# A macaron block of two expert layers and windowed attention: tiles turned by TensorE in place of DMA transposes

**Profile.** The page is one execution under the profiler, slowest core; times in us unless marked ns, Lnnn a source line. Parts: engine busy times, 40 slices in busy tenths (PEclk is TensorE's granted clock), DMA queues, the critical chain, the costliest instruction groups (busy, mean ns, idle before and its releaser), DMA issues.

```text
span 3031.8 us, 52059 instructions; the slowest of 8 cores (2975.9 to 3031.8 us)
## 1 busy us (share of the span) xinstructions
PE 1965.7 (65%) x15168; PEld 1096.0 (36%) x15168; DVE 1702.1 (56%) x4078; ACT 1071.3 (35%) x3169; POOL 415.3 (14%) x366
## 2 busy tenths in 40 slices
PE   0000000999279898988988898898988503856564
PEld 0000000444145555555555555555555201322221
DVE  2233332333238888888888888888887600423333
ACT  3232221000036565556665656565656300000000
POOL 1111111000111111111111111111110010111111
PEclk9999999999689999999999999999999656978887
DMA  8767675666847667666776667876665399999999
GB/s 177 180 164 180 164 176 115 139 154 150 164 104 131 142 144 149 128 141 142 150 144 137 138 137 150 142 138 142 131 135 116 91 155 157 215 195 232 239 211 241
DMA packets 834463, 472.66 MB, mean 156 GB/s; under 512 B 750610, under 2 KB 750740, under 8 KB 829460
## 3 DMA queue, kind: packets, MB, share of 16 engines
q1 hardware_dynamic: 775316, 285.01, 50.9%
q0 software_dynamic: 29216, 113.54, 17.3%
q10 hardware_dynamic: 29664, 70.79, 7.2%
HBM read 210.50 MB, written 121.11 MB: 109 GB/s over the span
## 4 chain that ended last, share of the span: by engine, by line
PE 42%; DMA 21%; DVE 11%; DVEq 9%; issue 5%; ACT 5%; another core or an unknown queue 4%; SPq 2%; ACTq 1%; POOL 0%; POOLq 0%
PE PS L388 13%; PE PS L443 9%; PE PS L456 8%; DMA xa<-x 6%; DMA xsT<-xs 6%; PE PS L449 4%; DVEq L658 3%; DVE mv L514 3%; PE PS L424 3%; DVEq L516 3%; PE PS L416 3%; DVE nmin L638 2%; PE PS L470 2%; DMA yg<-ys,slot 2%
## 5 line engine op out<-in xcount | busy, mean ns | idle before, releaser
L388 PE MATMUL PS<-wk,xsT 128*128 x2272 | 549.2, 406 | 307.6 <-DMA wk<-ew 130.1
L772 ACT ACTIVATE p<-PS,nmin 128x384 bf16<-128x384 f32 (+1 forms) x1024 | 572.8, 565 | 396.7 <-DVE nmin L638 391.0
L443 PE MATMUL PS<-xnT,wqk 128*128 128x256 bf16 x4096 | 511.9, 281 | 76.2 <-DMA xnT<-xn 76.2
L638 DVE TENSOR_REDUCE nmin<-PS 128x2 f32<-128x768 f32 (+1 forms) x512 | 468.4, 916 | 106.3 <-PE PS L424 102.7
L443 PEld LDWEIGHTS PS<-xnT,wqk 128*128 128x128 bf16 x4096 | 409.5, 101 | 138.6 <-issue 77.1
L388 PEld LDWEIGHTS PS<-wk,xsT 128*128 128x128 bf16 x2272 | 234.6, 103 | 621.5 <-issue 396.5
L623 DVE TENSOR_TENSOR yst<-PS,eb_sb 128x512 bf16<-128x512 f32 x284 | 182.9, 686 | 473.0 <-PE PS L388 322.1
L736 ACT ACTIVATE lnv<-mva,cf_sb 128x1 f32<-128x1 f32 x192 | 55.7, 290 | 811.6 <-DVE mva L518 811.6
L354 PE MATMUL PS<-rw_sb,xnaT 128*128 128x8 bf16 x512 | 22.7, 168 | 475.6 <-DMA xnaT<-xna 475.6
L649 DVE TENSOR_SCALAR p<-p,rec 128x384 bf16<-128x384 bf16 (+1 forms) x1024 | 312.8, 368 | 20.9 <-issue 1.3
L449 PE MATMUL PS<-wv,xnT 128*128 128x512 bf16 x1024 | 242.9, 380 | 19.6 <-ACT vtok L784 18.7
(11 more groups left out here) (84 smaller groups left out, 1806.4 us busy)
## 6 DMA issues: line engine op xcount, KB each, us to landing
ys<-yst ACTq DMA_DIRECT2D x142, 256.0 KB
xa<-x SPq DMA_DIRECT2D x64, 512.0 KB, 5.7
wk<-ew POOLq DMA_DIRECT2D x32, 1024.0 KB, 17.6
xb<-x SPq DMA_DIRECT2D x64, 512.0 KB, 4.7
y<-yo ACTq DMA_DIRECT2D x64, 512.0 KB
x<-x SPq DMA_DIRECT2D x64, 256.0 KB, 2.4
x2c<-x SPq DMA_DIRECT2D x64, 256.0 KB
eb_sb<-eb POOLq DMA_DIRECT2D x4, 1024.0 KB, 73.3
```

Of the source, the lines that this page charges most:

```text
L388: m = t.matmul(bank(k, 2 * (n % 3) + half), k.xsT[:, n % 3, kk, :], aps[2 * kk + half], start=(kk == 0), stop=(kk == KC - 1))
L443: m = t.matmul(bank(k, out, 256 * a, 256), k.wqk[:, kk, 128 * (f0 + a):128 * (f0 + a + 1)], k.xnT[:, g % 2, kk, :], start=(kk == 0), stop= ...
L638: v.tensor_reduce(k.nmin[:, u % 4, 2 * pair:2 * pair + 2], bass.AP(k.ps, 1024 * pair, [[4096, 128], [512, 2], [1, w]]), axis=AX.X, op=ALU. ...
L772: a.activation(k.p[:, u % 4, w * h:w * (h + 1)], bank(k, h, 0, w), AF.Exp, bias=k.nmin[:, u % 4, h:h + 1], scale=-1.0, accum_out=k.sums[:, ...
```

**Timings so far.**

| | before |
|---|---|
| time, median of 3 runs | 3058.66 us (3043.34 to 3061.77) |
| profiled execution: time | 3034.0 us |
| its span on the slowest core | 3031.8 us |
| TensorE busy | 1965.7 us (65%) |
| VectorE busy | 1702.1 us (56%) |
| ScalarE busy | 1071.3 us (35%) |
| GpSimd busy | 415.3 us (14%) |
| queue q1 (with the transposes) | 775316 packets, 285.01 MB, 50.9% of 16 engines' span |
| routing / first experts / attention / second experts begin at | 0 / 530 / about 870 / 2420 us |

**Reference program.**

```python
def ffn(x):                       # 8 experts, the best one for each token
    logits = xt @ router_w + router_b
    gate, idx = max(softmax(logits)), argmax(softmax(logits))
    return gate[:, None] * (xt @ expert_w[idx] + expert_b[idx])

def attn(x):                      # 16 heads of 64; each block of 128 queries sees 3 blocks of keys
    q, k, v = split(x @ w_qkv)
    scores = q @ kw.T * scale     # 128 x 384 per block and head, masked to |distance| <= 128
    return softmax(scores) @ vw @ w_proj + b_proj

x = x + 0.5 * ffn(layernorm(x))
x = x + attn(layernorm(x))
x = x + 0.5 * ffn(layernorm(x))
```

**Patch.** All DMA transposes go. xna and the pages are turned by TensorE's transpose into PSUM and copied out by ScalarE; pages are loaded plainly into xpg. p, xn2 and xn3 are turned by products with the identity, as further units ("t", "t2", "t3") in the order of units; logits and ranks of the second routing become units too ("lg", "rk"). Units share three banks in place of two; half of the turned tiles are copied out by VectorE, half by ScalarE. p is scaled on GpSimd. The routing's small operations on VectorE, in attention, are spread over steps in parts. The loads of x in routing have five buffers (three), xna has twelve (eight). In the first expert stage the bf16 expert weights are copied to DRAM, and these copies are loaded again from the last steps of attention on. The second expert stage scatters each token's number and gate to its slot, gathers x2 by slot, adds gate x (product + bias), and scatters the rows of y to their place straight from the page; before, ys was stored, gathered by block and combined.

```diff
-U0, U1 = -20, 4 * NBLK + 16
+TURN = 2
+R_XA = 5
+R_XNA = 12
+U0, U1 = -20, 4 * NBLK + 27
...
+        old = u - TURN
+        if 0 <= old < 4 * NBLK:
+            out += [(u, 0, "t", (old, 0)), (u, 0, "t", (old, 1))]
         if 0 <= g < NBLK // 2:
-            out.append((u, "qk", (g, j)))
...
+            out.append((u, 0, "qk", (g, j)))
+        for kind, half, at in (("t2", 0, -18), ("t2", 1, -17), ("t3", 0, 11), ("t3", 1, 12)):
...
+        if 0 <= old < 4 * NBLK:
+            out += [(u, 1, "t", (old, 2)), (u, 1, "t", (old, 3))]
...
+def by_dve(kind, which):
+
+    return kind in ("proj", "lg", "rk") or kind in ("t", "t2", "t3") and which[1] % 2 == 0
...
+NUNIT = 3
+
+
+def unit_bank(i):
+    return 5 + i % NUNIT
...
+    def turn_page(n):
+        q.landed(k.s_xpg, n)
+        q.wait_ge(k.s_pge, n - 1)
+        for kk in range(KC):
+            at = 1024 * (6 + n % 2) + 128 * kk
+            m = t.transpose(k.pt[:, at:at + 128], k.xpg[:, n % 3, 128 * kk:128 * kk + 128], k.cb[:, 256:384])
+        m.then_inc(k.s_pgT, 1)
...
     def unit(i):
...
+        if i >= NUNIT:
+            unit_out(q, k, i - NUNIT)
+        if kind == "t":
+            old, h = which
+            n = len(chunks_of(old // 4))
+            q.wait_ge(k.s_pn, old + 1)
+            for j in range(n):
+                at = 128 * (h * n + j)
+                m = t.matmul(bank(k, out, 128 * j, 128), k.p[:, old % 4, at:at + 128], ident, start=True, stop=True)
...
     def pv(u):
...
-        q.landed(k.s_pT, u)
+        for h in range(4):
+            unit_out(q, k, UNIT_AT["t", (u, h)])
...
+    def gated_bias(i):
...
+        for half in range(2):
+            h = slice(512 * half, 512 * half + 512)
+            m = v.scalar_tensor_tensor(k.z[:, i % 3, h], aps[half], k.mt[:, i, 1:2], k.x2g[:, i % 4, h],
+                                       op0=ALU.mult, op1=ALU.add)
...
+    def finish(i):
...
+            v.scalar_tensor_tensor(k.yo[:, i % 3, h], bank(k, 2 * (n % 3) + half), k.mt[:, i, 1:2], k.z[:, i % 3, h],
+                                   op0=ALU.mult, op1=ALU.add).then_inc(k.s_bias, 1)
...
     def recip(u):
         q.wait_ge(k.s_e, 4 * u + 4)
-        v.reciprocal(k.rec[:, u % 4, :], k.sums[:, u % 4, :])
-        v.drain()
-        w = 128 * len(chunks_of(u // 4))
-        for h in range(4):
-            x = k.p[:, u % 4, w * h:w * (h + 1)]
-            m = v.tensor_scalar(x, x, k.rec[:, u % 4, h:h + 1], None, op0=ALU.mult)
-        m.then_inc(k.s_pn, 1)
+        q.wait_ge(k.s_pn, u - 3)
+        v.reciprocal(k.rec[:, u % 4, :], k.sums[:, u % 4, :]).then_inc(k.s_rc, 1)
+        if route_part(u + 1, "P"):
+            v.drain()
...
+    def norm_p(u):
+        w = 128 * len(chunks_of(u // 4))
+        q.wait_ge(k.s_rc, u + 1)
+        for h in range(4):
+            x = k.p[:, u % 4, w * h:w * (h + 1)]
+            m = p.tensor_scalar(x, x, k.rec[:, u % 4, h:h + 1], 1.0, op0=ALU.mult, op1=ALU.mult)
+        m.then_inc(k.s_pn, 1)
...
+        if u == 4 * NBLK - 12:
+            unit_done(q, k, "qk", (NBLK // 2 - 1, 7))
+            weights_again(range(0, 7))
...
-        y.dma_start_transpose(k.xsT[:, n % 3, :, :], k.xs_d[128 * i:128 * i + 128, :]).then_inc(k.s_xsT[n % 3], 16)
+        q.wait_ge(k.s_pgT, n - 2)
+        y.dma_start(k.xpg[:, n % 3, :], k.xs_d[128 * i:128 * i + 128, :]).then_inc(k.s_xpg[n % 3], 16)
...
-        y.dma_start_transpose(k.pT[:, u % 4, 0:4 * n, :], k.p[:, u % 4, 0:512 * n]).then_inc(k.s_pT[u % 4], 16)
```

More of the change, by code:

```diff
@@ new lines, in fill_units @@
+        if (u - 29) % 16 == 0 and 0 <= (u - 29) // 16 < NBAT:
+            out.append((u, 1, "rk", (NBAT + (u - 29) // 16, 0)))
+        if (u - 13) % 4 == 0 and 0 <= (u - 13) // 4 < NBLK:
+            out.append((u, 1, "lg", ((u - 13) // 4, 0)))
+        if 0 <= old < 4 * NBLK:
+            out += [(u, 1, "t", (old, 2)), (u, 1, "t", (old, 3))]
+        if 0 <= g < NBLK // 2 and j in (1, 2, 5, 6):
+            i = (1, 2, 5, 6).index(j)
+            out.append((u, 1, "v", (2 * g + i // 2, i % 2)))
@@ L48, in fill_units @@
         for half, at in ((0, LAG + 4), (1, LAG + 5)):
             if (u - at) % 4 == 0 and 0 <= (u - at) // 4 < NBLK:
-                out.append((u, "proj", ((u - at) // 4, half)))
+                out.append((u, 1, "proj", ((u - at) // 4, half)))
     return out
+def by_dve(kind, which):
+    return kind in ("proj", "lg", "rk") or kind in ("t", "t2", "t3") and which[1] % 2 == 0
 UNITS = fill_units()
-UNIT_AT = {(kind, which): i for i, (_, kind, which) in enumerate(UNITS)}
+PARTS = {p: i for i, p in enumerate(
+    [(26, "P"), (27, "P"), (28, "P"), (28, "X"), (28, "Y"), (30, "P"), (31, "P"), (32, "P"), (32, "X"), (32, "Y"),
+     (33, "P"), (33, "X"), (33, "Y"), (34, "P"), (35, "P"), (36, "P"), (36, "X")])}
@@ L56 @@
+UNIT_AT = {(kind, which): i for i, (_, _, kind, which) in enumerate(UNITS)}
 BY_ACT = [0]
 BY_DVE = [0]
[L58 to L67, removed]
+for _u, _at, _kind, _w in UNITS:
+    BY_ACT.append(BY_ACT[-1] + (not by_dve(_kind, _w)))
+    BY_DVE.append(BY_DVE[-1] + by_dve(_kind, _w))
@@ L70 @@
+STEP_UNITS = {(u, at): [] for u in range(U0, U1) for at in range(2)}
+for _i, _x in enumerate(UNITS):
+    STEP_UNITS[_x[0], _x[1]].append(_i)
+NUNIT = 3
+def unit_bank(i):
+    return 5 + i % NUNIT
 class Queue:
@@ L214, in build_nc @@
     k.aT = sb("aT", [128, 2, KC, 128], BF16)
+    k.xn2 = sb("xn2", [128, 2, DM], BF16)
     k.x1 = sb("x1", [128, 8, DM], BF16)
@@ L225, in build_nc @@
     k.ps = ps.__enter__()
+    drop(len(held) - 1)
+    pt = nc.psum_tensor("PT", [128, 8192], BF16)
+    held.append(pt)
+    k.pt = pt.__enter__()
     k.s_c = sems("const", 5)
@@ L295, in logit_cols @@
 def logit_cols(m):
-    return 512 * (m % 2 if m < NBAT else 7)
+    return 512 * (m % 2)
 def rank_cols(m):
[L300 to L320, removed]
+    return 512 * (2 + m % 2)
+GROUPS = [(0, 8), (8, 40), (40, NPAGE)]
 class ExpertOffsets:
@@ L427, in unit @@
     def unit(i):
[L428 to L435, removed]
+        _, _, kind, which = UNITS[i]
+        out = unit_bank(i)
+        ident = k.cb[:, 256:384]
+        if i >= NUNIT:
[7 more added lines that the diff above has]
+                m = t.matmul(bank(k, out, 128 * j, 128), k.p[:, old % 4, at:at + 128], ident, start=True, stop=True)
+        elif kind == "t2":
+            b, half = which
+            q.wait_ge(k.s_xn[1], b + 1)
+            for j in range(4):
+                at = 512 * half + 128 * j
+                m = t.matmul(bank(k, out, 128 * j, 128), k.xn2[:, b % 2, at:at + 128], ident, start=True, stop=True)
+        elif kind == "t3":
+            b, half = which
+            q.wait_ge(k.s_xn[2], b + 1)
+            for j in range(4):
+                at = 512 * half + 128 * j
+                m = t.matmul(bank(k, out, 128 * j, 128), k.xn3[:, b % 8, at:at + 128], ident, start=True, stop=True)
+        elif kind == "lg":
+            b = which[0]
+            for half in range(2):
+                unit_out(q, k, UNIT_AT["t3", (b, half)])
+            m = logits(b, k.xn3T[:, b % 2, :, :], 512 * out)
+        elif kind == "rk":
+            m = ranks(which[0], 512 * out)
+        elif kind == "qk":
             g, j = which
@@ L438, in unit @@
             for blk in (2 * g, 2 * g + 1):
-                q.landed(k.s_x2T, blk)
+                for half in range(2):
+                    unit_out(q, k, UNIT_AT["t2", (blk, half)])
             q.landed(k.s_wb[j % 2:j % 2 + 1], 0)
@@ L476, in tensor_program, with turn_xa @@
         q.landed(k.s_c[i:i + 1], 0)
-    for b in range(NBLK + 3):
-        if b < NBLK:
[L479 to L482, removed]
+    def turn_xa(b):
+        q.wait_ge(k.s_xn[0], b + 1)
+        q.wait_ge(k.s_xe, b - 1)
+        for kk in range(KC):
+            at = 1024 * (4 + b % 2) + 128 * kk
+            m = t.transpose(k.pt[:, at:at + 128], k.xna[:, b % R_XNA, 128 * kk:128 * kk + 128], k.cb[:, 256:384])
+        m.then_inc(k.s_tp, 1)
+    for b in range(NBLK + 4):
+        if b < NBLK:
+            turn_xa(b)
+        if 1 <= b <= NBLK:
+            q.wait_ge(k.s_xe, b)
+            m, j = (b - 1) // BAT, (b - 1) % BAT
+            if j == 0:
+                q.wait_ge(k.s_rr, m - 1)
+            logits(b - 1, k.xnaT[:, (b - 1) % 2, :, :], logit_cols(m) + NE * j).then_inc(k.s_lg, 1)
+        if b >= 7 and b % 4 == 3:
+            m = b // BAT - 1
+            q.wait_ge(k.s_rr, m - 1)
+            ranks(m, rank_cols(m)).then_inc(k.s_rk, 1)
     experts(0)
     for u in range(U0, U1):
-        here = STEP_UNITS[u]
         if 0 <= u < 4 * NBLK:
             scores(u, 0)
-        if here:
-            unit(here[0])
+        for i in STEP_UNITS[u, 0]:
+            unit(i)
         if 0 <= u < 4 * NBLK:
             scores(u, 1)
-        for i in here[1:]:
+        for i in STEP_UNITS[u, 1]:
             unit(i)
@@ L495, in tensor_program @@
             pv(u - LAG)
[L496 to L501, removed]
+    q.wait_ge(k.s_ua, BY_ACT[-1])
+    q.wait_ge(k.s_ud, BY_DVE[-1])
     experts(1)
```

(232 more changed lines are left out.)

401 lines of the change are left out of this document (208 added, 193 removed).

**Forecast.** The prediction took TensorE to bound attention, over half the span. It summed routing -110, first experts +36, attention +200 and the end -250 to -124, forecasting 2935 us, range 2770 to 3070.

**After the run.** Run time went up by 15.9%.

The changed kernel takes 3550.54 us (median of 10 runs, 3529.16 to 3773.27) against 3060.22 us (3037.56 to 3084.62): the ratio is 1.159, with a 95% interval of 1.155 to 1.164. It is slower, and the time lies far above the forecast range of 2770 to 3070 us. In some executions of each of these kernels the cores of one die show a lower clock and the time is longer (3773.27 us is one); the ratio and the times measured in the experiments leave those out.

The account below looks back on a forecast made before the run.

Parts of the forecast that it names:

- Attention costs 200 us more: Attention stretch, 870 to 2480 us: 16 identity products per step, 63 ns each, 257 us in all, counted +200 for idle time filled.
- The rival to a slower kernel: Attention: GpSimd scalings and copies from three shared banks make a step 7.5 us, losing 390, about 3125 us; chance slower 0.15.
- Routing gains 110 us: Routing, ending at 530 us: without transposes sharing the queues and with five buffers, an estimated 420 us, -110.
- The first expert stage loses 36 us: First expert stage, 248 us of TensorE for 71 pages: eight turns a page add 36 us.
- The end gains 250 us: From 2420 to 3032 us: early weights, no transposes or second pass; pages 4.0 to 4.4 us, about 300 plus 60, -250.

**Why the prediction was wrong.**

It forecast 2935 us and a gain; the kernel takes 3550 us. Three of the four terms of its sum were about right in size; the fourth, attention, was off by 640 us.

**The main cause of the outcome.** In attention TensorE now puts short groups of products, called units (turns of the probabilities p and of the normalised tiles xn2 and xn3, router logits lg, projections), into three banks of PSUM, the memory its results go to. Each unit needs the bank of the third unit before it, so TensorE stops wherever ScalarE or VectorE has not copied that one out, and both make their instructions in the order of the program, with unrelated waits ahead of the copies. Once per block of four steps ScalarE's copy of its half of xn3T, the turned xn3, stood behind a layer-norm operation that waited for VectorE's statistics: 62 waits of TensorE up to 5.5 us, 285 us in all. Its copy of xnT stood behind exponentials (108 us), VectorE's copy of lg behind statistics (49 us). After such idle stretches the projections ran at the low level of TensorE's clock (1.2 in place of 2.4 GHz): 536 ns each in place of 388, 129 us. That this part is the order and not the work is shown by edits that only moved operations within a step: with ScalarE's copies ahead of its layer-norm operations the kernel took 3360 us, with VectorE's third statistics moved behind its copies as well 3277 us, and with ScalarE's copies of xn2T and xn3T ahead of the step's last two exponentials too 3050 us, 493 us under the changed kernel's profiled execution of 3543 us. Attention had lost 842 us; the three moves gave back 482 us of it, and 360 us remain.

**Attention costs 200 us more, by 16 products of 63 ns per step.** This step failed. It priced TensorE's work and put the waits for the copies at nothing: "VectorE about even, ScalarE stays below TensorE" compares sums of busy time, and the sums were indeed small (54% and 49% of the stretch). What they don't show is which copy TensorE needs next and what stands ahead of it. The stretch grew by 842 us. The products were priced low too: they are 396 us of busy time in place of 257 (296.1 us for the 2944 of p, 101 ns each, and 99.8 us for the 1024 of xn2 and xn3), as they come in short groups (three in 0.33 us, six in a row in 0.50). But that is not where the 842 us lie: with the three orders mended, leaving out two thirds of the products for p made the kernel only 26 us faster (3024.8 against 3050.3 us).

**The rival to a slower kernel: scalings on GpSimd and copies out of three shared banks make a step 7.5 us, in all 3125 us.** Half right. The copies out of the banks were the place, with 9.6 us a step in place of 6.0. GpSimd was not: its four scalings take 2.3 us a step (569 ns each, where 0.8 us was estimated), TensorE waited 1.7 us for them in all, and with the scaling back on VectorE the kernel took 3803 us. That a step takes 7.5 us once the orders are mended is the rival's number, but no run shows that it is so for the rival's reasons.

**Routing gains 110 us.** Right in size: it ended at 399.7 in place of 530.1 us. VectorE waited for x 19 times before, 127 us in all, and twice now, 32 us. The two changes made there, no DMA transposes and five buffers for x, were not tried apart, so which of them gained it is not shown.

**The first expert stage loses 36 us, by eight turns a page.** Right: 40 us. A page takes 3.90 us (3.45 us of products, 0.45 us of turns) where it took 3.49, and TensorE waits only 8.3 us in all for pages.

**The end gains 250 us, by weights loaded early and pages of 4.0 to 4.4 us.** Right: 242 us. The chain of waits of the changed kernel passes from the last ranks to the first product in 51 us, with no 130 us for weights in it, and the 71 pages then take 317.5 us, 4.5 us each (start us, length us, what):

```profile
3189.55 17.75 DMA xs<-xn,slot
...
3214.87 6.65 DMA xpg<-xs
...
3221.66 1.01 PE PT L417 x8
3222.67 1.14 issue
3223.81 6.53 PE PS L439 x16
```

**What stays open.** With the three orders mended the kernel still takes 3050 us, 115 more than forecast and no less than before the change, and a step 7.5 us against 6.0. From 1200 to 2000 us TensorE is busy 88% of the time there (702 us), 6.6 us a step where it was 5.4 before, so the added work is most of the difference by size. Yet leaving out two thirds of the products for p took 0.5 us of busy time from a step and only 0.2 us from its length. Apart from a few for xn (the longest 39 us, at the start of attention), TensorE's remaining waits in the steps are at most 1.8 us. The largest sums are for copies again, on VectorE: 45 us for the copy of a projection, which comes last in VectorE's step, and 45 and 25 us for its halves of xnT and xn3T. What moving those would gain was not tried.

**What to carry to other kernels.**

Moving work from the DMA queues to TensorE through a shared set of PSUM banks turned each copy out of PSUM, in this kernel, into something that the next groups of products wait for. Before pricing such a change by busy time, write down for each unit which copy frees its bank, and what stands ahead of that copy on the engine that makes it; try the copy before operations that wait for another engine. When no engine is near full and the time is longer, look at the order in the queues first: here moving a few lines was worth 490 us.

**What the runs showed of the hardware.**

TensorE's clock: after an idle stretch of 5.19 us a projection's eight products took 3.57 us at a granted clock of 0.50, in place of 1.89 us at 1.00. From 1200 to 2000 us the mean granted clock was 0.87; with the three orders mended it was 0.99. The Trainium skill, "TensorE: Matmul & The Clock Gate", section "Loop structure matters more than you think", sketches a loop in which copying a result out of PSUM does not cool TensorE, and the next tile's products follow at once. Here the next products waited for the copies, and the clock fell; the condition in that sketch is what failed.

GpSimd's addition held up VectorE's normalisation of xn where the two met. It takes 536 ns on average in the kernel before (first line), 1088 ns in the changed kernel (second), and 539 ns again with the scalings back on VectorE (third):

```profile
L522 DVE TENSOR_SCALAR xn<-x,mva,inv 128x1024 bf16<-128x1024 bf16 x128 | 68.6, 536 | 36.2 <-ACT inv L739 36.2
```

```profile
L611 DVE TENSOR_SCALAR xn<-x,mva,inv 128x1024 bf16<-128x1024 bf16 x128 | 139.2, 1088 | 10.3 <-ACT inv L939 10.3
```

```profile
L611 DVE TENSOR_SCALAR xn<-x,mva,inv 128x1024 bf16<-128x1024 bf16 x128 | 68.9, 539 | 10.4 <-ACT inv L943 10.4
```

The mean hides two kinds. In the changed kernel 57 of the 128 overlap GpSimd's addition of the projection's bias and take 1.77 us on average; 67 that overlap neither the addition nor a scaling take 0.54 us, and the four beside a scaling 0.62 us. In the kernel before, and with the scalings back on VectorE, none overlaps the addition. One of the 57, beside its addition:

```profile
1805.61 2.12 POOL L1115 TENSOR_TENSOR x<-x,bproj_sb 128x1024 bf16<-128x1024 bf16 x1
...
1806.28 1.74 DVE L611 TENSOR_SCALAR xn<-x,mva,inv 128x1024 bf16<-128x1024 bf16 x1
```

The Trainium skill, "SBUF — State Buffer", section "SBUF: two separate sides", says that an operation of GpSimd and certain ones of VectorE lock a shared pair of ports for a whole instruction, and the other waits. The trace agrees as far as it goes: this normalisation began 0.67 us after the addition and ended 0.29 us after the addition's end. It cost 71 us of VectorE's time over the span; what it cost the kernel no run shows by itself.
